# Raw rows and decays of the first two recurrent steps in the last mixture half; a share of the products B times xi on GpSimd

## The diff under test

The raw rows and decays of steps 0 and 1 are both made in the second half of the last block's down projection (slices 12 and 20), so `xnTB[1]` moves to another place in memory and is loaded earlier. In step 0 the products B times xi of the even chunks go from VectorE to GpSimd. In the later steps Abs and Relu of the softplus stand between the evictions of pair 5 instead of behind them. The first two folds move from slices 2 and 4 to 5 and 7, the low-rank matmuls from slice 25 to 27, and the load of `Wxp` waits until the last transpose.

```diff
 AT_TR = (12, 20)
-AT_LOW = 25
-AT_BC0 = 12
-AT_FOLD6 = {2: 0, 4: 1, 20: 2, 26: 3}
+AT_LOW = 27
+AT_RAW = (12, 20)
+AT_FOLD6 = {5: 0, 7: 1, 20: 2, 26: 3}
 AT_FOLD7 = {8: 4, 10: 5, 22: 6, 25: 7}
...
 ybf = [at(f"ybf{i}", MC * T, BF16, r_wo1 + 16384 * i) for i in range(2)]
-xnTB = [at("xnTB0", KC * T, BF16, r_xnt), at("xnTB1", KC * T, BF16, r_h)]
+xnTB = [at("xnTB0", KC * T, BF16, r_xnt), at("xnTB1", KC * T, BF16, r_x)]
 Bsb = [at(f"Bsb{i}", T, F32, r_h + 8192 + 2048 * i) for i in range(4)]
...
-xo = [at(f"xo{i}", DM, F32, a) for i, a in enumerate((r_x, r_x + 4096, r_mx, r_xnt))]
+xo = [at(f"xo{i}", DM, F32, a) for i, a in enumerate((r_h, r_h + 4096, r_mx, r_xnt))]
 bx = [at(f"bx{i}", T, F32, r_r1 + 2048 * i) for i in range(2)]
...
 s_bx = sem("s_bx")
+s_bxp = sem("s_bxp")
+def by_pool(n):
+    return n < MC and n % 2 == 0
 s_hs = sem("s_hs")
...
                 sp.dma_start(out=xnTB[0][:], in_=xnT_d[0]).then_inc(s_xl[0], 16)
+                sp.wait_ge(s_fold, KC)
+                sp.dma_start(out=xnTB[1][:], in_=xnT_d[1]).then_inc(s_xl[1], 16)
             for half in range(2):
...
         sp.wait_ge(s_dn, 8 * NT)
-        sp.dma_start(out=xnTB[1][:], in_=xnT_d[1]).then_inc(s_xl[1], 16)
-        sp.wait_ge(s_fold, KC)
         load_xg(0)
...
         pool.wait_ge(s_xs[1], 16 * ((NB * NT - NP) // 2))
+        pool.wait_ge(s_tr, NB * NT)
         pool.dma_start(out=Wxp[:], in_=wxp_d).then_inc(s_wxp, 16)
...
         softplus(0)
+        softplus(1)
         for t in range(NT):
...
                 n = MC * t + mc
+                if by_pool(n):
+                    pool.wait_ge(s_bce, 2 * n + 1)
+                    pool.wait_ge(s_xze, 2 * n + 1)
+                    if n >= 2:
+                        pool.wait_ge(s_hs, n - 1)
+                    pool.tensor_tensor(bx[n % 2][:], Bsb[n % 4][:], xis[n % 4][:], op=ALU.mult
+                                       ).then_inc(s_bxp, 1)
                 if t + 1 < NT:
...
                     pool.tensor_copy(hcar[:, mc:mc + 1], hb[n % 2][:, T - 1:T]).then_inc(s_hc, 1)
-                if mc == 11 and t + 1 < NT:
+                if mc == 11 and 1 < t + 1 < NT:
                     softplus(t + 1)
...
                             fold(AT_FOLD6[fc])
-                        if fc == AT_BC0 and last:
-                            pe.wait_ge(s_g, 8 * t + 4)
-                            raw_bc(0, 0)
-                            raw_delta(0, 1)
+                        if fc in AT_RAW and last:
+                            i = AT_RAW.index(fc)
+                            if i == 0:
+                                pe.wait_ge(s_g, 8 * t + 4)
+                            raw_bc(i, 2 * i)
+                            raw_delta(i, 2 * i + 1)
                     if t == 0 and fc % 4 == 0:
...
                     pe.wait_ge(s_wbc, 16)
-                    pe.wait_ge(s_dls, 2)
+                    pe.wait_ge(s_bcr, 2)
+                    pe.wait_ge(s_dls, 4)
             if 8 * t + p > 0:
...
                     xz(t, 2 * p + i, 1)
-                if p == 3 and t + 1 < NT:
+                if p == 3 and 1 < t + 1 < NT:
                     pe.wait_ge(s_dls, 2 * (t + 1))
-                    if t == 0:
-                        pe.wait_ge(s_g, 8 * NT)
                     raw_bc(t + 1, 6)
-                if p == 4 and t + 1 < NT:
+                if p == 4 and 1 < t + 1 < NT:
                     pe.wait_ge(s_bcr, t + 2)
...
         delta_sum(0, 1)
+        delta_sum(1, 3)
         for n in range(N + 2):
...
-                dve.wait_ge(s_bce, 4 * (n // 2) + (1 if n % 2 == 0 else 3))
-                dve.wait_ge(s_xze, 2 * n + 1)
-                dve.tensor_tensor(bx[n % 2][:], Bsb[n % 4][:], xis[n % 4][:], op=ALU.mult).then_inc(s_bx, 1)
+                if not by_pool(n):
+                    dve.wait_ge(s_bce, 4 * (n // 2) + (1 if n % 2 == 0 else 3))
+                    dve.wait_ge(s_xze, 2 * n + 1)
+                    dve.tensor_tensor(bx[n % 2][:], Bsb[n % 4][:], xis[n % 4][:], op=ALU.mult
+                                      ).then_inc(s_bx, 1)
             if n >= 2:
...
                     dve.wait_ge(s_hc, n - 1)
-                dve.wait_ge(s_bx, n + 1)
+                if by_pool(n):
+                    dve.wait_ge(s_bxp, n // 2 + 1)
+                else:
+                    dve.wait_ge(s_bx, n + 1 - (n // 2 if t == 0 else MC // 2) - (1 if t == 0 else 0))
                 dve.tensor_tensor_scan(hb[n % 2][:], arep[t % 2][:], bx[n % 2][:],
...
                                          op0=ALU.mult, op1=ALU.add).then_inc(s_yp, 1)
-            if mc == 9 and t + 1 < NT:
+            if mc == 9 and 1 < t + 1 < NT:
                 delta_sum(t + 1, 6)
...
-        def delta_parts(t):
+        def delta_abs(t):
             act.wait_ge(s_dls, 2 * (t + 1))
             act.activation(la[:], rl[:], AF.Abs).then_inc(s_dl, 1)
+        def delta_relu(t):
+            act.wait_ge(s_dl, 4 * t + 1)
             act.activation(rl[:], rl[:], AF.Relu).then_inc(s_dl, 1)
...
         def log_part(t):
-            load_act_set(act, SET_EXP_LN)
             act.wait_ge(s_dl, 4 * t + 2)
...
             act.activation(la[:], la[:], AF.Ln, bias=1.0).then_inc(s_dl, 1)
-            load_act_set(act, SET_SILU)
         def decay(t):
-            load_act_set(act, SET_EXP_LN)
             act.wait_ge(s_spl, t + 1)
...
             act.activation(arep[t % 2][:], rl[:], AF.Exp, scale=nacol[:]).then_inc(s_ar, 1)
-            load_act_set(act, SET_SILU)
...
             if not more:
-                evict_bc(0, 0)
-                evict_delta(0, 1)
-                delta_parts(0)
-                log_part(0)
-                act.wait_ge(s_nac, 2)
-                decay(0)
+                load_act_set(act, SET_EXP_LN)
+                for i in range(2):
+                    evict_bc(i, 2 * i)
+                    evict_delta(i, 2 * i + 1)
+                    delta_abs(i)
+                    delta_relu(i)
+                    log_part(i)
+                    act.wait_ge(s_nac, 2)
+                    decay(i)
+                load_act_set(act, SET_SILU)
             gunits(t, 1)
...
                     act.activation(xis[n % 4][:], bank(4), AF.Identity).then_inc(s_xze, 1)
+                    if i == 1 and p == 5 and 1 < t + 1 < NT:
+                        delta_relu(t + 1)
                     act.wait_ge(s_xz, 2 * n + 2)
                     act.activation(szs[n % 4][:], bank(5), AF.Silu).then_inc(s_xze, 1)
-                if t + 1 < NT:
+                    if i == 0 and p == 5 and 1 < t + 1 < NT:
+                        delta_abs(t + 1)
+                if 1 < t + 1 < NT:
                     if p == 3:
...
                     if p == 5:
-                        delta_parts(t + 1)
+                        load_act_set(act, SET_EXP_LN)
                         log_part(t + 1)
+                        load_act_set(act, SET_SILU)
                     if p == 6:
+                        load_act_set(act, SET_EXP_LN)
                         decay(t + 1)
+                        load_act_set(act, SET_SILU)
 return nc
```

## The program it belongs to

```
xn = layernorm(x)                                  # [4096, 1024] per core
# mixture: four experts, the two best by gate, shared Wi and Wo
base = xn @ Wi.T ; lora_e = (xn @ A_e.T) @ B_e
g  = silu(sum_e w_e * (relu(base + lora_e) @ Wo.T))
# recurrence
xi, z = split(xn @ W_in)                           # 2048 columns each
delta, B_raw, C_raw = split(xi @ W_xp)             # 1, 64, 64 columns
B = B_raw @ W_B ; C = C_raw @ W_C                  # 2048 columns each
a = exp(softplus(delta) * -exp(A_log))             # one decay per row
h_t = a_t * h_(t-1) + (B * xi)_t
s = ((C * h + D * xi) * silu(z)) @ W_out
```

## Where the time went without the edit

| what | before |
|---|---|
| time, median of 3 runs | 1727.37 us |
| the profiled execution's own time | 1727.49 us |
| its span on the slowest core (all cores 1719.5 to 1726.0) | 1726.0 us |
| TensorE busy | 1671.0 us, 97% |
| VectorE busy | 1059.9 us, 61% |
| ScalarE busy | 568.8 us, 33% |
| GpSimd busy | 194.6 us, 11% |
| granted clock of TensorE, 1020 to 1050 us | 0.89 |
| one table load of ScalarE | 1.28 us |
| B times xi of one chunk on VectorE (L892) | 0.69 us |
| sum of two 128x512 f32 tiles on GpSimd (L391) | 1.26 us |

### One profiled run, no edit

One profiled execution on the slowest core, in us unless ns is written; L12 is line 12 of the kernel. 1 busy time (PEld: TensorE's weight loads), 2 busy tenths in 40 slices (PEclk: granted clock), 3 DMA queues, 4 the chain that ended last, 5 costly groups with the idle time before them and its releaser, 6 DMA issues.

```text
span 1726.0 us, 24584 instructions; the slowest of 8 cores (1719.5 to 1726.0 us)
## 1 busy us (share of the span) xinstructions
PE 1671.0 (97%) x8157; PEld 730.7 (42%) x8320; DVE 1059.9 (61%) x1563; ACT 568.8 (33%) x906; POOL 194.6 (11%) x188
## 2 busy tenths in 40 slices
PE   5999999999999999999999998999999999999998
PEld 2444444444444444444444433444444444444443
DVE  5743735627627447265253187777777777777775
ACT  2222213122122122121121464453535353545331
POOL 4000000000000000000010012222322232222000
PEclk9999999999999999999999999999999999999999
DMA  9992112112021122032577700121211212121113
GB/s 180 181 174 62 50 37 77 59 56 66 31 68 50 37 68 62 26 93 52 109 133 133 163 21 26 60 86 62 86 62 49 80 50 86 62 86 62 61 62 116
DMA packets 56525, 133.16 MB, mean 77 GB/s; under 512 B 6224, under 2 KB 26832, under 8 KB 53840
## 3 DMA queue, kind: packets, MB, share of 16 engines
q1 hardware_dynamic: 47184, 96.56, 16.9%
q0 software_dynamic: 9216, 35.00, 12.5%
HBM read 126.70 MB, written 39.85 MB: 96 GB/s over the span
## 4 chain that ended last, share of the span: by engine, by line
PE 93%; DMA 2%; issue 2%; ACT 1%; DVE 0%; SPq 0%; POOL 0%; DVEq 0%; ACTq 0%; POOLq 0%
PE ps L440 25%; PE ps L604 25%; PE ps L508 24%; PE ps L610 13%; PE ps L430 2%; PE ps L589 2%; DMA Wi<-wi 1%; PE ps L494 1%; DMA xh<-x 0%; PE ps L502 0%; PE ps L486 0%; PE ps L422 0%; ACT Csb L1069 0%; DMA xq<-xq_d 0%; ACT xis L1075 0%
## 5 line engine op out<-in xcount | busy, mean ns | idle before, releaser
L604 PE MATMUL ps<-xnTB,W_in 128*128 128x512 bf16 x1989 | 448.4, 381 | 19.1 <-ACT xis L1075 12.6
L440 PE MATMUL ps<-xnT_s,Wi 128*128 128x512 bf16 x1999 | 452.0, 381 | 6.2 <-issue 2.4
L508 PE MATMUL ps<-Wo,h 128*128 128x512 bf16 x2002 | 445.5, 380 | 3.0 <-issue 0.9
L604 PEld LDWEIGHTS ps<-xnTB,W_in 128*128 128x128 bf16 x2048 | 195.2, 98 | 270.2 <-issue 47.0
L440 PEld LDWEIGHTS ps<-xnT_s,Wi 128*128 128x128 bf16 x2048 | 195.7, 98 | 256.9 <-issue 32.3
L508 PEld LDWEIGHTS ps<-Wo,h 128*128 128x128 bf16 x2048 | 199.1, 98 | 241.5 <-issue 6.8
L975 ACT ACTIVATE r<-ps 128x1024 bf16<-128x1024 f32 x128 | 130.8, 1023 | 333.5 <-PE ps L430 187.7
L610 PE MATMUL ps<-W_out,ybf 128*128 128x512 bf16 x1015 | 229.2, 379 | 0.8 <-issue 0.5
L789 DVE SCALAR_TENSOR_TENSOR v<-ps,w2r 128x1024 bf16<-128x1024 f32 x128 | 150.8, 1220 | 113.9 <-PE ps L430 113.9
L777 DVE TENSOR_TENSOR h<-r,w1r 128x1024 bf16<-128x1024 bf16 x128 | 87.3, 683 | 189.5 <-ACT r L975 189.1
L399 POOL COPY hcar<-hb 128x1 f32<-128x1 f32 x112 | 147.3, 1315 | 466.4 <-DVE hb L922 466.4
(11 more groups left out here) (89 smaller groups left out, 828.1 us busy)
## 6 DMA issues: line engine op xcount, KB each, us to landing
xo<-x SPq DMA_DIRECT2D x32, 512.0 KB, 3.7
out<-xo SPq DMA_DIRECT2D x32, 512.0 KB, 2.6
xb<-x SPq DMA_DIRECT2D x28, 512.0 KB, 7.9
Wi<-wi POOLq DMA_DIRECT2D x16, 512.0 KB, 36.7
xnT<-xnT_s SPq DMA_DIRECT2D x8, 1024.0 KB, 7.9
Wo<-wo POOLq DMA_DIRECT2D x16, 512.0 KB, 81.3
g<-gout SPq DMA_DIRECT2D x16, 512.0 KB, 3.9
W_in<-w_in POOLq DMA_DIRECT2D x16, 512.0 KB, 8.5
```

Source lines behind the costliest of these rows:

```text
L440: mm = pe.matmul(bank(4 * (g % 2) + q), Wi[:, c:c + 128], xnT[:, kc * T:(kc + 1) * T], start=(opens and kc == 0), stop=(kc == KC - 1), ski ...
L508: return pe.matmul(bank(4 * half + b), h[:, fc * T + b * 128:fc * T + (b + 1) * 128], Wo[:, (32 * half + fc) * 512:(32 * half + fc + 1) * ...
L604: mm = pe.matmul(bank(4 + k), W_in[:, c:c + 128], xnTB[t % 2][:, kc * T:(kc + 1) * T], start=(kc == 0), stop=(kc == KC - 1))
```

## Forecast, written ahead of the run

TensorE, busy 97% of the span at full granted clock, was taken as the bound, so only its waits could be won. Terms 9.9 + 5.4 + 2 - 0.8 = 16.5 us gave 1711 us, range 1707 to 1717.

## On the chip

Run time went down by 1.2%.

The change makes the kernel faster by 1.2%: the ratio to the kernel before is 0.9884, with a 95% interval of 0.9864 to 0.9903. The kernel took 1706.19, 1706.39 and 1707.64 us, beside 1725.53 to 1727.78 us before. In some executions of either kernel the cores of one die run at a lower clock, 1924.89 and 2012.66 us in two of the four timed here; all figures leave them out, though the median over the four, 1816.27 us, counts them.

A forecast was written before the change was run, and what follows sets the result against it.

The forecast's parts named there:

- the one on the folds: Seventh down projection: first fold waits 2.2 us for the gate's evictions; coming three slices later should save about 2 us.
- The first step: First recurrent step: about 9.9 us lost behind ScalarE's softplus and decay, 7.2 us of it xi-eviction waits, the rest slower matmuls.
- The matmuls moved into the mixture half: Last mixture half: 2.9 us of matmuls only move there; ScalarE is idle, so no new wait was expected.
- The six later steps: Later recurrent steps: 5.4 us of xi-eviction waits, some 0.9 us each, go by placing Abs and Relu between evictions.
- the later weight load: Folds: their weight is now loaded later; in the slower case this stalls TensorE by 5 us.
- GpSimd's products: First step: products of about 1.3 us replace VectorE's 0.69; pair stays near 7.5 us, nothing gained, at most 1 us lost.
- The feared way to a slower kernel: GpSimd's products at about 3 us stretch first-step pairs some 2 us, weight stalls 5 us, Abs and Relu late: 1732; chance 0.02.

## Looking back

### Why the prediction came out too small

The main cause of the outcome: in the first recurrent step ScalarE's softplus and decay stood in front of the evictions that TensorE waits for, and moving that work into the last mixture half took the step from 72.94 to 60.41 us at a price of 2.82 us there. With that move alone undone, these two stages were 10.15 us longer again. The prediction gave a saving of 16.5 us, 1711 us in all with a range of 1707 to 1717; the kernel ran at 1706.2 to 1707.6 us, a saving of some 20 us.

The step that failed is the one on the folds, the matmuls of the seventh down projection that make the folded matrix. It took their 2 us from the wait at the first fold alone and put the wait of the low-rank matmuls for the last transposes, in the same stage, at nothing.

- The first step was to gain 9.9 us net of the moved matmuls. It gained 12.53 - 2.82 = 9.7 us. This term was right, and so were its two parts, waits and a lower clock: in the kernel with the move alone undone TensorE waited 7.4 us for ScalarE, and the matmuls behind the first wait ran at a granted clock of 0.50.
- The matmuls moved into the mixture half were to cost 2.9 us and no new wait. They cost 2.82 us on every core.
- The six later steps were to gain 5.4 us. They gained 6.36, and with Abs and Relu alone put back behind the evictions 7.3 us were lost. The mechanism holds; the term was too small because it was taken from the list of waits, some 0.9 us a step. The time from pair 6 to pair 7 of a step was 12.02 us before the change and is 11.00 after it, 1.02 us. A listed wait begins where the last matmul ends, 0.38 us after its start, while matmuls that need not wait start 0.22 us apart (32 of them take 7.08 us, 16 take 3.63); the list leaves out the difference. One of the six steps lost a further 0.27 us before the change. With only the second step's raw rows and decay put back in the first step, Abs and Relu still early, the same step lost 0.26 us again. So this part hangs on that move; by what path stays open.
- The folds were to gain 2 us: the first of them waited 2.2 us and now comes three slices later. The seventh down projection gained 3.73 us, 2.6 to 5.3 by core, and mostly by another way. The low-rank matmuls moved as well, by two slices, and what the first fold waits for starts from them: their result goes through the gate on VectorE and ScalarE, and ScalarE evicts the fold's bank behind that. The first fold starts 11.10 us after the low-rank matmuls before the change, core 0, and after it, core 6:

```profile
815.62 1.05 PE L422 MATMUL ps<-xnT_s,Apad 128*64 128x512 bf16 x8 [2.37 <-DVE xnT_s L696]
...
826.72 1.11 PE L486 MATMUL ps<-Wxp,winT 128*128 128x129 bf16 x16 [2.17 <-ACT gout L983]
```

```profile
816.59 1.05 PE L436 MATMUL ps<-xnT_s,Apad 128*64 128x512 bf16 x8
...
827.69 1.10 PE L500 MATMUL ps<-Wxp,winT 128*128 128x129 bf16 x16 [1.31 <-ACT gout L1004]
```

So the wait of the first fold fell only from 2.2 to 1.3 us, by the one slice that is left of three less two. What went altogether is the wait in the first of these rows, 2.37 us here and 1.6 to 2.8 by core. As the mean of eight cores, the 3.73 us are 2.1 us of waits for the transposes, 0.5 us less wait at the first fold, and 1.1 us of slower matmuls behind these two waits, which five of the cores had before the change (granted clock 0.50 from 828 to 831 us on core 0) and none has after it. The prediction took the later weight load for a risk, and it was a gain: with only this load early again, the last transpose ended 24.65 us into the stage in place of 20.31 on the core compared. The weight itself lands 26.4 to 29.2 us into the stage, before the first fold at 34.9. Putting only the slices back cost 1.30 us on average, putting only the load back 0.20 us.

- GpSimd's products were to gain nothing on the path and to cost up to 1 us, entered as 0.8. They cost nothing: with all products on VectorE the first step took the same 60.41 us. Nothing gained was right, as TensorE keeps its 7.55 us a pair either way. They did not relieve VectorE either: while GpSimd's product runs, VectorE's own products wait for it, and what VectorE was spared (5.6 us) it gave back (5.3 us).

The terms as measured are 9.7 + 6.4 + 3.7 + 0, or 19.8 us, against 9.9 + 5.4 + 2 - 0.8. The feared way to a slower kernel, GpSimd's products at 3 us and a stall at the later weight, did not come about: the products took 1.15 to 1.65 us. Its figure of 1732 us is not the sum of its parts either: eight pairs at 2 us, the stall of 5 us and the 5.4 us of the later steps on top of 1711 give about 1737.

### What to carry to other kernels

Where one engine bounds a stage, work of a helper engine costs as much as it delays the next release, not as much as it lasts: the same softplus and decay cost 10 us in a step of 7.55 us pairs, about 1 us in steps whose pairs hold 3.5 us more of matmuls, and no wait in a stage where ScalarE had time. Take the loss from the pitch of a repeated group, not from the list of waits: the pitch also holds what the list leaves out, and the slower clock behind a wait. Before moving work to a later place to hide its wait, find what the release starts from; if that moves too, only the difference is won. Price every listed wait of the stage that a change reaches, not only the one that it aims at. A load that is early for no reader can delay others; look at what shares the transfer engines before calling it harmless.

### What the runs showed of the hardware

VectorE's product waits for nearly the whole of GpSimd's. In the changed kernel's timeline of the first step:

```profile
998.83 1.16 POOL L409 TENSOR_TENSOR bx<-Bsb,xis 128x512 f32<-128x512 f32 x1 [0.67 <-ACT xis L1099]
998.90 1.64 DVE L930 TENSOR_TENSOR t<-Csb,hb 128x512 f32<-128x512 f32 x1
```

VectorE's product starts 0.07 us after GpSimd's and ends 0.55 us after its end; alone it takes 0.68 us. The Trainium skill states in "SBUF — State Buffer", section "Who interferes with whom", that a VectorE instruction with two SBUF inputs contends with a GpSimd instruction that reads SBUF, and it calls the pair of ports that they share an exclusive lock; the 1.64 us agree.

A wait of one length does not lower the clock on every core. With the low-rank matmuls and the first two folds back in their old slices, waits of 2.16 to 2.26 us at the first fold were followed by the full clock on six cores and by a granted clock of 0.66 and 0.59, from 826 to 830 us, on two, so that the same stage took 62.9 to 63.0 us or 64.5 to 64.6.

A table switch of ScalarE cost its 1.28 us and no more: in the changed kernel's second step the load starts at 1106.79 and Exp at 1108.08. The Trainium skill, "ScalarE: Activation LUTs", section "What ACT_TABLE_LOAD costs", adds a drain of about 1.38 us to each switch; this trace shows none there, and the measurement decides.
